# The last block's probabilities summed four steps at a time on VectorE, and the first layer's last value tile in two column halves

## The chip, the cores and the metric

One Trainium2 chip, all 8 NeuronCores, one image of the batch on each core; the cores do not talk to each other. The metric is the device time in microseconds of the slowest core, over repeated runs. Below, PE is TensorE, PEld its weight loads, DVE is VectorE, ACT is ScalarE, POOL is GpSimd.

## The reference, cut to what matters

Four attention layers follow one another on x of shape (8, 256, 32, 32), so 256 channels by 1024 pixels for one core. Layers 0 and 1 begin with a group norm; each adds its result to x.

```
def layer01(x):                                  # layers 0 and 1, other weights
    h = group_norm(x) * w + b                    # 32 groups, mean and variance over 8 channels x 1024 pixels
    q, k, v = Wq h + bq, Wk h + bk, Wv h + bv
    attn = softmax(q^T k * 256**-0.5, over keys)
    return x + Wp (v attn) + bp
def layer2(x):                                   # no norm, q and k of 32 channels
    return gamma * (v softmax(q^T k)) + x
def layer3(x):                                   # the last layer: 8 heads of 32 channels
    q, k, v = split(x^T w_proj + b_proj)
    attn = softmax(q k^T * 32**-0.5, axis=2)
    return (attn v) w_out + b_out + x
```

The softmax of the last layer needs, for each query and head, the sum of its exponentials over 1024 keys: the denominator. How these sums are made is what the larger part of the change is about.

## The kernel before, in words

The kernel is written engine by engine: each engine has its own list of instructions in a fixed order, and semaphores tie the lists together. Nothing is scheduled automatically, so the order in which the code is written is the order on that engine.

**The last layer** goes in 32 steps. Step s belongs to block n = s // 8 (a group of four heads and a chunk of 512 queries, four blocks in all) and to key tile s % 8. On PE a step is four score matmuls (`score3`, L732, one a head, 128 keys by 512 queries), then the four value matmuls of the step before (`weigh3`, L743), then in every second step four matmuls with a tile of ones (`add_denominators`, L750), which add up the exponentials over the 128 keys of a tile into the bank of denominators. Through step 19, row maxima for the next block (`row_max3`, L705 on PE, L1290 on DVE) are mixed in; from step 21 the scores have four PSUM banks in place of three.

ACT takes the exponentials of a step out of the score banks into one of five SBUF buffers (`exp3`, L984, four instructions of 128x512). The buffers are called, in the order of s % 5, `h`, `probs`, `raw23` (`raw` in the trace), `probs3a` and `probs3b`. Before exp3 writes a buffer, it waits until the step that held it five steps ago has been weighed and summed. At the first step of a block ACT also copies out the value sums of the block before (`copy_heads`, L990), for which `weigh3` of that step waits.

POOL adds the buffers of two neighbouring steps, 128x2048 each, into the first of them (`sum_pair`, L1074), so that one group of four ones-matmuls counts for two steps. It does this for the 15 pairs up to steps 28 and 29; the last two steps, 30 and 31, have a group of ones each. POOL also divides a finished block by its denominators (`divide_heads`, L1079), once DVE has turned them into reciprocals (`invert_denominators`: transpose L1315, reciprocal L1319, transpose L1321, spread over three steps of the next block). The last block is divided by DVE itself.

After step 31 PE does the first output projection (`project(0, 0)`, L772, which needs block 2 divided), then the groups of ones that are left, the last `weigh3`, and the other projections.

**The first layer's end.** `weigh(l, ch, mt, keys)` (L548, its matmuls are recorded at L392) multiplies the turned probabilities by the values for one chunk of 512 columns and one tile of 128 channels: 24 matmuls into one bank. DVE's `finish` (L1206) adds bank, bias and x, and `statistics` (L1106) takes the mean and variance of the new x for the next layer's group norm; `normalise` (L1111 and on) joins them. On PE, behind the last `weigh` of layer 0, stand the eight matmul records of `make_u_weights(1)` (L409), which wait for none of that, and then `group_mean(1)` (L456), which waits for the joined statistics.

## Time and profile before

| | |
|---|---|
| time, median of 3 runs | 352.18 us (351.81 to 352.85) |
| the profiled execution's own time | 352.14 us |
| its span on its slowest core (core 4) | 350.3 us; the cores lie between 349.2 and 350.3 us |
| lies around the span | 1.84 us |
| busy share of the span | PE 97%, PEld 67%, DVE 62%, ACT 48%, POOL 45% |
| granted TensorE clock, 304 to 338 us | 1.00 of full speed |

How to read it: the metric is the slowest core's time, which is the span and what lies around it. A busy PE counts overlapping records, so 97% says that it hardly ever lacked work, not that nothing can be saved on it. Which work ends last is read from the chain, in which each microsecond of the span is given to one instruction.

### The profile page before, as it was taken

The page shows a single profiled execution, that of the slowest core. Times are in us where ns is not written, and L with a number is a line of the kernel's source. Part 1 is how long each engine was busy: PE and PEld are TensorE (multiplying, and loading weights), DVE is VectorE, ACT ScalarE, POOL GpSimd, SP SyncE. Part 2 cuts the span into 40 slices and gives each one's busy share as a digit, 9 for nine tenths or more (in the row PEclk, how much of TensorE's full clock was granted, in tenths as well). Part 3 has the DMA queues.
Part 4 walks back from the last instruction along what each step waited for, and adds up shares of the span by engine and source line. Part 5 has one row for each costly group of instructions (what it writes and reads, how often), then busy time and mean ns, then how long its engine had stood idle before and what let it go on. Part 6 is the DMA issues. An engine that isn't in the chain of part 4 may idle for free.

```text
span 350.3 us, 4778 instructions; the slowest of 8 cores (349.2 to 350.3 us)
## 1 busy us (share of the span) xinstructions
PE 338.5 (97%) x1854; PEld 235.2 (67%) x1854; DVE 217.7 (62%) x353; ACT 168.0 (48%) x309; POOL 157.1 (45%) x95
## 2 busy tenths in 40 slices
PE   8999999999999999999799999999999999999994
PEld 6788887888888878878599767744445545333331
DVE  3375689454956894636975389498777877501032
ACT  1252555210725653324874314666554657588710
POOL 1111656300016563002892616467655567789920
PEclk9999999999999999999999999999999999999998
DMA  6830000000000000000000045568100000000002
GB/s 186 283 82 0 1 2 0 3 0 0 2 0 0 2 2 2 0 0 2 0 2 1 0 98 118 123 158 196 35 0 0 2 1 2 0 2 2 0 30 92
DMA packets 7239, 12.49 MB, mean 36 GB/s; under 512 B 1616, under 2 KB 2832, under 8 KB 7216
## 3 DMA queue, kind: packets, MB, share of 16 engines
q1 hardware_dynamic: 6736, 11.64, 12.4%
q0 software_dynamic: 192, 0.39, 0.5%
q8 instruction: 15, 0.25, 0.3%
q10 hardware_dynamic: 288, 0.15, 0.2%
q14 instruction: 8, 0.07, 0.1%
HBM read 4.80 MB, written 1.05 MB: 17 GB/s over the span
## 4 chain that ended last, share of the span: by engine, by line
PE 84%; DVE 11%; ACT 2%; issue 1%; ACTq 0%; DVEq 0%
PE banks L392 33%; PE banks L732 10%; PE banks L743 9%; PE banks L705 6%; PE banks L545 5%; PE banks L750 4%; PE banks L618 3%; DVE full_max L1195 2%; PE banks L772 2%; DVE row_max L1193 2%; DVE half_max L1290 2%; PE banks L666 2%; DVE turned L1201 1%; PE banks L476 1%; PE banks L417 1%; PE banks L668 1%
## 5 line engine op out<-in xcount | busy, mean ns | idle before, releaser
L1290 DVE TENSOR_REDUCE half_max<-banks 128x1 f32<-128x512 f32 x96 | 59.4, 680 | 20.0 <-PE banks L705 20.0
L392 PE MATMUL banks<-turned,v_hi 128*128 128x512 f32 (+1 forms) x224 | 62.4, 365 | 0.0
L1030 POOL TENSOR_TENSOR rden<-den,neg_one 128x1 f32<-128x1 f32 x24 | 13.0, 540 | 84.8 <-ACT probs L881 84.8
L732 PE MATMUL banks<-turned 97*128 97x512 f32 x128 | 48.3, 422 | 0.3 <-ACT h L984 0.3
L1032 POOL TENSOR_TENSOR probs<-probs,rden 128x1024 f32<-128x1024 f32 x24 | 45.4, 1894 | 1.9
L392 PEld LDWEIGHTS banks<-turned,v_hi 128*128 128x128 f32 x224 | 39.2, 189 | 6.4 <-issue 0.7
L732 PEld LDWEIGHTS banks<-turned 97*128 97x128 f32 x128 | 23.2, 189 | 27.7 <-issue 13.0
L392 PE MATMUL banks<-turned,v_lo 128*128 128x512 f32 (+1 forms) x112 | 40.3, 360 | 0.0
L881 ACT ACTIVATE probs<-banks,bias 128x1024 f32<-128x1024 f32 x24 | 26.8, 1116 | 28.1 <-DVE bias L1196 25.2
L705 PE MATMUL banks<-turned 96*128 96x512 f32 x96 | 39.7, 419 | 0.5 <-DVE half_max L1290 0.3
L1201 DVE TENSOR_TENSOR turned<-banks,turned 128x512 fp32r<-128x512 f32 x48 | 30.8, 683 | 13.2 <-ACT turned L887 13.2
L887 ACT ACTIVATE turned<-banks 128x512 fp32r<-128x512 f32 x48 | 26.2, 596 | 22.7 <-PE banks L545 22.6
L545 PE MATMUL banks<-ident_mean,probs 128*128 128x128 f32 x192 | 25.6, 275 | 1.6 <-DVE turned L1201 1.6
L392 PE MATMUL banks<-h_hi,u_hi 128*128 128x512 f32 x64 | 25.9, 404 | 0.0
L545 PEld LDWEIGHTS banks<-ident_mean,probs 128*128 128x128 f32 x192 | 21.8, 141 | 5.9 <-issue 3.6
L705 PEld LDWEIGHTS banks<-turned 96*128 96x128 f32 x96 | 18.1, 189 | 10.8 <-DVE half_max L1290 8.0
L392 PE MATMUL banks<-h_hi,u_lo 128*128 128x512 f32 x64 | 25.1, 392 | 0.0
L392 PE MATMUL banks<-h_lo,u_hi 128*128 128x512 f32 x64 | 25.0, 390 | 0.0
L1193 DVE TENSOR_REDUCE row_max<-banks 128x1 f32<-128x1024 f32 x16 | 19.6, 1222 | 7.0 <-PE banks L392 6.7
L392 PEld LDWEIGHTS banks<-turned,v_lo 128*128 128x128 f32 x112 | 21.1, 188 | 3.3
L1206 DVE SCALAR_TENSOR_TENSOR xa<-banks,o_b,xa 128x512 f32<-128x512 f32 x12 | 9.0, 750 | 21.5 <-PE banks L392 21.5
L1303 DVE TENSOR_REDUCE half_max<-banks 128x2 f32<-128x1024 f32 x16 | 18.5, 1216 | 5.3 <-PE banks L682 5.2
(177 smaller groups left out, 639.5 us busy)
## 6 DMA issues: line engine op xcount, KB each, us to landing
turned<-u_lo SPq DMA_DIRECT2D x24, 64.0 KB, 2.0
turned<-v_lo SPq DMA_DIRECT2D x12, 128.0 KB, 2.4
turned<-v_hi SPq DMA_DIRECT2D x12, 128.0 KB, 2.3
turned<-u_hi SPq DMA_DIRECT2D x18, 64.0 KB, 2.0
xa<-in_x SPq DMA_DIRECT2D x2, 512.0 KB, 5.7
raw<-in_w SPq DMA_DIRECT2D x4, 256.0 KB, 5.5
raw<-in_w SPq DMA_DIRECT2D x2, 512.0 KB, 6.9
out<-xa SPq DMA_DIRECT2D x4, 256.0 KB, 2.8
```

Source lines behind the costliest of these rows:

```text
L392: ins = mm(dst, lhs[i], rhs[j], start=first and n == 0, stop=last and n == 2)
L545: ins = nc.tensor.transpose(turn_bank(half)[:, j, :], probs[:, it % PB, tile(half * TCH + j)], ident)
L705: mm(max_bank(c), stacks[g][0][0:ST, ch, hd, tile(t)], stacks[g][1][0:ST, half, hd, :], start=True, stop=True).then_inc(max3_made, 1)
L732: mm(dst, stacks[g][1][0:ST + 1, jt // TCH, hd, tile(jt % TCH)], stacks[g][0][0:ST + 1, ch, hd, :], start=True, stop=True).then_inc(ring3_ ...
L743: ins = mm(banks[D * hd:D * (hd + 1), PV_BANK, :], v3[:, jt, (n // NCH * HG + hd) * D:(n // NCH * HG + hd + 1) * D], probs3[s % PB3][:, hd ...
L881: run(probs[:, it % PB, :], pair(2 * (it % 2)), ACT.Exp, bias=bias[:, it:it + 1], scale=SCALE_C if l < 2 else 1.0, accum_out=den[:, it:it ...
L887: run(turned_half(0, it, half), turn_bank(half), ACT.Copy).then_inc(turned_hi[l], 1)
L1032: tt(probs[:, it % PB, :], probs[:, it % PB, :], rden[:, it:it + 1].to_broadcast([P, N]), ALU.mult).then_inc(p_done[l], 1)
L1193: link(nc.vector.tensor_reduce(row_max[:, at], pair(2 * (it % 2)), AX_X, ALU.max))
L1201: tt(turned_half(1, it, half), turn_bank(half), turned_half(0, it, half).bitcast(F32), ALU.subtract).then_inc(turned_lo[l], 1)
L1290: nc.vector.tensor_reduce(half_max[:, n % 2, m // NCH, m % NCH:m % NCH + 1], max_bank(c), AX_X, ALU.max).then_inc(max3_done, 1)
L1303: nc.vector.tensor_reduce(of_heads[:, at:at + 2, t], banks[:, first:first + 2, :], AX_X, ALU.max).then_inc(first_done, 1)
```

## The change

In the last layer POOL sums pairs only for steps 0 to 19. From step 20 on, DVE does all sums. For steps 20 to 23 and 24 to 27 it adds the pair (`sum_pair`), adds that to the third step's buffer (`carry_pair`) and then the fourth step's (`sum_pair` again), so that one group of ones counts for four steps. For the last block's end it adds steps 28 and 29, then step 30 on top (`add_to_last_pair`); step 31 keeps a group of ones of its own. In all there are eight additions of 128x2048 on DVE in place of five on POOL, and 14 groups of ones in place of 17. POOL divides block 2 as soon as it can, with no sums left to do.

In the first layer the last value tile (`weigh(0, 1, 1)`) is made in two halves of 256 columns, in two banks, each with its own `finish` and its own statistics; the group norm joins three parts for that tile in place of two.

```
+QUADS = range(5, 7)
+QUAD_AT = 6
+ALONE_FROM = 5
...
+        def last_parts(l, ch, mt):
+            whole = (6 + mt, (0, TCH))
+            return [(6 + mt, (0, TCH // 2)), (LAST_BANK, (TCH // 2, TCH))] if l == 0 and ch == NCH - 1 and mt == CT - 1 else [whole]
...
+        SUMS = []
+        for _k in range(STEPS3 // 2 - 1):
+            if _k // 2 not in QUADS:
+                SUMS.append((2 * _k + SUM_AT, _k))
+            elif _k % 2:
+                SUMS.append((4 * (_k // 2) + QUAD_AT, _k))
...
-                    weigh(l, 1, 1, all_keys)
+                    for bank, tiles in last_parts(l, 1, 1):
+                        weigh(l, 1, 1, all_keys, tiles, bank)
...
             project(0, 0, range(NG))
-            denominators(STEPS3 // 2 - 2)
-            add_denominators(STEPS3 - 2, False, False)
+            denominators(len(SUMS) - 1)
...
                     if before % 2:
-                        act.wait_ge(sum3_done, before // 2 + 1)
+                        act.wait_ge(*pair_added(before // 2))
+                    elif carried(before // 2 + 1):
+                        act.wait_ge(sum3_dve, dve_adds(before // 2) + 1)
                     else:
-                        act.wait_ge(sum3_used, before // 2 + 1)
+                        act.wait_ge(sum3_used, sum_used(before))
...
-            for k in range(STEPS3 // 2 - 1):
+            for k in range(2 * ALONE_FROM):
                 sum_pair(k)
                 if k % (NT // 2) == 1 and k > 1:
                     divide_heads(k // (NT // 2) - 1)
+            divide_heads(BLK - 2)
...
             def finish(l, ch, mt):
+                for part, (bank, tiles) in enumerate(last_parts(l, ch, mt)):
+                    dve.wait_ge(acc_made[l], ch * CT + mt + 1 + part)
+                    at = slice(tiles[0] * P, tiles[1] * P)
+                    x_at = xa[:, mt, chunk(ch)][:, at]
+                    stt(out=x_at, in0=banks[:, bank, at], scalar=o_b[:, l, mt:mt + 1], in1=x_at,
+                        op0=ALU.add, op1=ALU.add).then_inc(x_new[l], 1)
+                    if len(last_parts(l, ch, mt)) > 1:
+                        dve.wait_ge(x_new[l], ch * CT + mt + 1 + part)
+                        nc.vector.bn_stats(stats[:, mt, ch + part, :], x_at).then_inc(stats_made, 1)
...
+            def carry_pair(q):
+                k = 2 * q + 1
+                dve.wait_ge(*pair_added(k - 1))
+                dve.wait_ge(pv3_made, 2 * k + 1)
+                third, pair_sum = (probs3[s % PB3].rearrange("p h n -> p (h n)") for s in (2 * k, 2 * k - 2))
+                tt(third, third, pair_sum, ALU.add).then_inc(sum3_dve, 1)
+                dve.wait_ge(sum3_dve, dve_adds(k) - 1)
+            def sum_pair(k):
+                dve.wait_ge(pv3_made, 2 * k + 1)
+                dve.wait_ge(ring3_free, ring("score", 2 * k + 1, HG - 1)[0] + 1)
+                both, other = (probs3[s % PB3].rearrange("p h n -> p (h n)") for s in (2 * k, 2 * k + 1))
+                tt(both, both, other, ALU.add).then_inc(sum3_dve, 1)
+            def add_to_last_pair(s):
+                k = STEPS3 // 2 - 2
+                dve.wait_ge(sum3_dve, dve_adds(k))
+                dve.wait_ge(ring3_free, ring("score", s, HG - 1)[0] + 1)
+                both, other = (probs3[i % PB3].rearrange("p h n -> p (h n)") for i in (2 * k, s))
+                tt(both, both, other, ALU.add).then_inc(sum3_dve, 1)
...
                 maxima = list(maxima_by(s))
+                if s % 4 == 0 and s // 4 - 1 in QUADS:
+                    carry_pair(s // 4 - 1)
+                for k in range(STEPS3 // 2 - 1):
+                    if alone(k) and s == 2 * k + 2:
+                        sum_pair(k)
+                if s == STEPS3 - 1:
+                    add_to_last_pair(STEPS3 - 2)
```

PE from the value matmuls of step 23 to those of step 27, before. `turned` stands for the scores, `raw` on the right for the values, `ones` for a group of ones:

```order
L743 MATMUL banks<-probs3a,raw 32x512 x4
L750 MATMUL banks<-h,ones 32x512 x4
L732 MATMUL banks<-turned 128x512 x4
L743 MATMUL banks<-probs3b,raw 32x512 x4
L732 MATMUL banks<-turned 128x512 x4
L743 MATMUL banks<-h,raw 32x512 x4
L750 MATMUL banks<-raw23,ones 32x512 x4
L732 MATMUL banks<-turned 128x512 x4
L743 MATMUL banks<-probs,raw 32x512 x4
L732 MATMUL banks<-turned 128x512 x4
L743 MATMUL banks<-raw23,raw 32x512 x4
L750 MATMUL banks<-probs3b,ones 32x512 x4
```

The same place of the changed kernel, whose lines are L772 for scores, L783 for values and L790 for ones:

```order
L783 MATMUL banks<-probs3a,raw 32x512 x4
L772 MATMUL banks<-turned 128x512 x4
L783 MATMUL banks<-probs3b,raw 32x512 x4
L772 MATMUL banks<-turned 128x512 x4
L783 MATMUL banks<-h,raw 32x512 x4
L790 MATMUL banks<-raw23,ones 32x512 x4
L772 MATMUL banks<-turned 128x512 x4
L783 MATMUL banks<-probs,raw 32x512 x4
L772 MATMUL banks<-turned 128x512 x4
L783 MATMUL banks<-raw23,raw 32x512 x4
L772 MATMUL banks<-turned 128x512 x4
```

The groups of ones on `h` (steps 20 and 21, in step 24) and on `probs3b` (steps 24 and 25, in step 28) are gone; the one on `raw23` stays in step 26 and now stands for steps 20 to 23.

DVE from the inversion of block 1 to that of block 3, before:

```order
L1319 RECIPROCAL rden_turned<-rden3 128x16
L1321 STREAM_TRANSPOSE rden3<-rden_turned 128x512
L1315 STREAM_TRANSPOSE rden3<-banks 128x512
L1319 RECIPROCAL rden_turned<-rden3 128x16
L1321 STREAM_TRANSPOSE rden3<-rden_turned 128x512
L1331 SCALAR_TENSOR_TENSOR xa<-banks,out_b,xa 128x512
L1315 STREAM_TRANSPOSE rden3<-banks 128x512
```

The same stretch of the changed kernel; L1402 is `sum_pair`, L1394 `carry_pair`, L1410 `add_to_last_pair`, L1369, L1373 and L1375 the inversion of block 2:

```order
L1402 TENSOR_TENSOR h<-h,probs 128x2048
L1394 TENSOR_TENSOR raw23<-raw23,h 128x2048
L1402 TENSOR_TENSOR raw23<-raw23,probs3a 128x2048
L1402 TENSOR_TENSOR probs3b<-probs3b,h 128x2048
L1369 STREAM_TRANSPOSE rden3<-banks 128x512
L1394 TENSOR_TENSOR probs<-probs,probs3b 128x2048
L1402 TENSOR_TENSOR probs<-probs,raw23 128x2048
L1373 RECIPROCAL rden_turned<-rden3 128x16
L1375 STREAM_TRANSPOSE rden3<-rden_turned 128x512
L1402 TENSOR_TENSOR probs3a<-probs3a,probs3b 128x2048
L1410 TENSOR_TENSOR probs3a<-probs3a,h 128x2048
L1385 SCALAR_TENSOR_TENSOR xa<-banks,out_b,xa 128x512
```

Eight additions now stand between the inversions, and the three parts of block 2's inversion stand among them: the reciprocal and the second transpose behind the fifth and sixth addition.

PE behind step 31, before:

```order
L772 MATMUL banks<-raw,out_w 128x512 x2
L750 MATMUL banks<-probs3a,ones 32x512 x4
L750 MATMUL banks<-h,ones 32x512 x4
L750 MATMUL banks<-probs,ones 32x512 x4
L743 MATMUL banks<-probs,raw 32x512 x4
L772 MATMUL banks<-raw,out_w 128x512 x6
```

And in the changed kernel, where L816 is the projection:

```order
L816 MATMUL banks<-raw,out_w 128x512 x2
L790 MATMUL banks<-probs3a,ones 32x512 x4
L790 MATMUL banks<-probs,ones 32x512 x4
L783 MATMUL banks<-probs,raw 32x512 x4
L816 MATMUL banks<-raw,out_w 128x512 x6
```

The group on `h` (step 30) is gone; the first of the two groups left now waits for DVE's eighth addition.

## Rows read from the trace of the kernel before

**Rows 1.** The page: shares of the span in the chain that ended last, by engine.

```profile
PE 84%; DVE 11%; ACT 2%; issue 1%; ACTq 0%; DVEq 0%
```

**Rows 2.** The chain in order of time, last layer: start us, length us, what.

```profile
313.60 1.14 PE banks L732 x4
314.74 0.99 PE banks L743 x8
315.73 0.86 PE banks L750 x8
316.59 1.12 PE banks L732 x4
317.72 0.99 PE banks L743 x8
318.71 1.12 PE banks L732 x4
...
334.05 1.92 PE banks L772 x4
335.97 2.71 PE banks L750 x24
```

**Rows 3.** The timeline, ACT in the last block: start us, busy us, what.

```profile
306.72 2.06 ACT L984 ACTIVATE probs<-banks 128x512 f32<-128x512 f32 x4 [1.48 <-PE banks L732]
314.15 2.06 ACT L984 ACTIVATE probs3b<-banks 128x512 f32<-128x512 f32 x4
316.07 0.63 ACT L990 ACTIVATE probs<-banks 128x512 f32<-128x512 f32 x1
327.36 2.06 ACT L984 ACTIVATE probs3b<-banks 128x512 f32<-128x512 f32 x4 [0.93 <-PE banks L732]
```

**Rows 4.** The timeline, DVE in the last block; in brackets the idle time before.

```profile
321.76 0.72 DVE L1315 STREAM_TRANSPOSE rden<-banks 128x512 f32<-128x512 f32 x1 [17.28 <-PE banks L750]
322.51 0.25 DVE L1319 RECIPROCAL rden_turned<-rden 128x16 f32<-128x16 f32 x1
322.80 0.71 DVE L1321 STREAM_TRANSPOSE rden<-rden_turned 128x512 f32<-128x512 f32 x1
336.01 0.75 DVE L1331 SCALAR_TENSOR_TENSOR xa<-banks,out_b,xa 128x512 f32<-128x512 f32 x1 [12.50 <-PE banks L772]
```

**Rows 5.** Groups of instructions by form on DVE: busy us, mean ns of one.

```profile
L1206 DVE SCALAR_TENSOR_TENSOR xa<-banks,o_b,xa 128x512 f32<-128x512 f32 x12 | 9.0, 750 | 21.5 <-PE banks L392 21.5
L1106 DVE BATCH_NORM_STATS2 stats<-xa 128x6 f32<-128x512 f32 x8 | 5.2, 688 | 4.8 <-DMA xa<-in_x 4.7
...
L1265 DVE TENSOR_TENSOR v_w_lo<-raw,v_w_hi 128x512 fp32r<-128x512 f32 x1 | 0.7, 685 | 0.0
...
L1263 DVE TENSOR_TENSOR qk_w_lo<-raw,qk_w_hi 128x384 fp32r<-128x384 f32 x1 | 0.6, 552 | 0.0
```

**Rows 6.** The timeline, POOL in the last block.

```profile
307.33 1.28 POOL L1079 TENSOR_TENSOR raw<-probs,rden 128x512 f32<-128x512 f32 x1
...
324.38 4.59 POOL L1074 TENSOR_TENSOR probs<-probs,raw 128x2048 f32<-128x2048 f32 x1 [0.50 <-ACT raw L984]
...
328.91 1.30 POOL L1079 TENSOR_TENSOR raw<-probs,rden 128x512 f32<-128x512 f32 x1
```

**Rows 7.** The timeline where layer 0 ends, PE and DVE.

```profile
83.62 1.91 PE L409 MATMUL banks<-raw 128*128 128x258 f32 x8
83.82 0.75 DVE L1206 SCALAR_TENSOR_TENSOR xa<-banks,o_b,xa 128x512 f32<-128x512 f32 x1 [3.97 <-PE banks L392]
...
85.67 0.30 PEld L456 LDWEIGHTS banks<-mv,dev_mean 128*128 128x128 f32 x2 [0.55 <-DVE mv L1111]
```

**Rows 8.** The chain, other places: matmul rows of 258, 512 and 256 columns.

```profile
13.61 1.86 PE banks L409 x8
...
70.14 13.66 PE banks L392 x60
...
161.87 1.43 PE banks L392 x12
```

More of the change, by code:

```diff
@@ L144, in col @@
             return small[:, at:at + width]
-        stats = sb("stats", [P, CT, NCH, 6])
+        stats = sb("stats", [P, CT, NCH + 1, 6])
         mv = sb("mv", [P, CT, 2])
@@ L326, in rows_copied, with sums_at, sums_through, sum_used @@
             return (ring3_free, ring("rows", n, 0)[0] + 1) if n else (rows_done, 1)
-        def sum_pairs(s):
-            return range((s - SUM_AT) // 2, (s - SUM_AT) // 2 + 1) if s >= SUM_AT and s % 2 == 0 else range(0)
+        SUMS = []
[4 more added lines that the diff above has]
+                SUMS.append((4 * (_k // 2) + QUAD_AT, _k))
+        def sums_at(s):
+            return [g for g, (at, _) in enumerate(SUMS) if at == s]
+        def sums_through(n):
+            return sum(k < (n + 1) * NT // 2 for _, k in SUMS)
+        def sum_used(s):
+            return [k for _, k in SUMS].index(s // 2) + 1
+        def carried(k):
+            return k % 2 == 1 and k // 2 in QUADS
+        def alone(k):
+            return k // 2 >= ALONE_FROM
+        def dve_adds(k):
+            return sum(carried(i) + alone(i) for i in range(k + 1))
+        def pair_added(k):
+            return (sum3_dve, dve_adds(k)) if alone(k) else (sum3_pool, k + 1)
         def stack(eng, n, of_group, done):
@@ L560, in weigh @@
                 for jt in keys:
-                    ins = mm3(banks[:, 6 + mt, at], halves(v_both, full, jt, tile(mt)), [turned[:, ch, part, jt, at] for part in range(2)],
+                    ins = mm3(banks[:, 6 + mt if bank is None else bank, at], halves(v_both, full, jt, tile(mt)), [turned[:, ch, part, jt, at] for part in range(2)],
                               jt == 0, jt == NT - 1)
-                if keys[-1] == NT - 1 and tiles[1] == TCH:
+                if keys[-1] == NT - 1 and (tiles[1] == TCH or len(last_parts(l, ch, mt)) > 1):
                     ins.then_inc(acc_made[l], 1)
@@ L751, in add_denominators, with denominators @@
                 return ins
-            def denominators(k):
-                n, at = k // (NT // 2), k % (NT // 2)
-                pe.wait_ge(sum3_done, k + 1)
-                if k == 0:
+            def denominators(g):
+                k = SUMS[g][1]
+                n = k // (NT // 2)
+                if g == 0:
                     pe.wait_ge(unit_full, qk_before(len(UNITS)))
-                if at == 0 and n:
+                first, last = g == 0 or SUMS[g - 1][1] // (NT // 2) < n, n < BLK - 1 and g + 1 == sums_through(n)
+                pe.wait_ge(*pair_added(k))
+                if g + 1 == len(SUMS):
+                    pe.wait_ge(sum3_dve, dve_adds(k) + 1)
+                if first and n:
                     pe.wait_ge(inverted, (DIVIDE_PARTS - 1) * (n - 1) + 1)
-                ins = add_denominators(2 * k, at == 0, at == NT // 2 - 1)
+                ins = add_denominators(2 * k, first, last)
                 ins.then_inc(sum3_used, 1)
@@ L811, in _ @@
                     weigh3(s - 1)
-                for k in sum_pairs(s):
-                    denominators(k)
+                for g in sums_at(s):
+                    denominators(g)
                 if jt == ROWS_AT and n + 1 < BLK:
@@ L1073, in sum_pair @@
                 both, other = (probs3[s % PB3].rearrange("p h n -> p (h n)") for s in (2 * k, 2 * k + 1))
-                tt(both, both, other, ALU.add).then_inc(sum3_done, 1)
+                tt(both, both, other, ALU.add).then_inc(sum3_pool, 1)
             def divide_heads(n):
@@ L1108, in normalise @@
             def normalise(l):
-                dve.wait_ge(stats_made, (l + 1) * CT * NCH)
+                dve.wait_ge(stats_made, (l + 1) * CT * NCH + l)
                 for t in range(CT):
-                    nc.vector.bn_aggr(mv[:, t, :], stats[:, t, :, :].rearrange("p a s -> p (a s)")).then_inc(mv_made[l], 1)
+                    parts = NCH + (l if t == CT - 1 else 0)
+                    nc.vector.bn_aggr(mv[:, t, :], stats[:, t, 0:parts, :].rearrange("p a s -> p (a s)")).then_inc(mv_made[l], 1)
                 dve.wait_ge(gmean_made, l + 1)
@@ L1203, in finish @@
             def finish(l, ch, mt):
-                dve.wait_ge(acc_made[l], ch * CT + mt + 1)
-                stt(out=xa[:, mt, chunk(ch)], in0=banks[:, 6 + mt, :], scalar=o_b[:, l, mt:mt + 1], in1=xa[:, mt, chunk(ch)],
-                    op0=ALU.add, op1=ALU.add).then_inc(x_new[l], 1)
+                for part, (bank, tiles) in enumerate(last_parts(l, ch, mt)):
[7 more added lines that the diff above has]
+                        nc.vector.bn_stats(stats[:, mt, ch + part, :], x_at).then_inc(stats_made, 1)
             def attend(l):
@@ L1267, in _ @@
                 finish(0, 1, t)
-                dve.wait_ge(x_new[0], CT + t + 1)
-                statistics(1, [t])
+                if t < CT - 1:
+                    dve.wait_ge(x_new[0], CT + t + 1)
+                    statistics(1, [t])
             normalise(1)
@@ L1309, in invert_denominators @@
                     if n < BLK - 1:
-                        dve.wait_ge(sum3_used, (n + 1) * (NT // 2))
+                        dve.wait_ge(sum3_used, sums_through(n))
                     else:
```

5 lines of the change are left out of this document (3 added, 2 removed).

## The prediction

> **What bounds the kernel now.** I read the chain that ended last, first as shares and then in order of time: PE holds 84% of it, DVE 11% [rows 1]. In the last block the chain is PE alone, piece after piece without a gap: score matmuls of a step 1.12 to 1.14 us, value matmuls 0.99, a group of ones 0.86 [rows 2]. So a step with ones takes 2.99 us (313.60 to 316.59) and one without 2.12 (316.59 to 318.71). A group of ones taken out there saves its 0.86, as long as what the next matmuls wait for is ready that much earlier. I then read the timelines of the three engines that must be. ACT needs 2.06 us for a step's exponentials [rows 3], just under PE's 2.12. DVE is nearly empty: before its transpose at 321.76 it idled 17.28 us, before the last layer's first output 12.50 [rows 4]. POOL's additions take 4.59 us [rows 6].
>
> **What is removed.** Three groups of ones: in step 24, in step 28, and one of the three behind the first projection, which take 2.71 us together, 0.90 each [rows 2]. With 0.86 each that is 3 x 0.86 = 2.58 us of PE time on the path. The two quads keep a group in steps 26 and 30.
>
> **The eight additions on DVE.** The trace has no DVE addition of 128x2048. Its nearest rows with both inputs in SBUF are 128x384 at 552 ns and 128x512 at 685 [rows 5]: 133 ns for 128 elements, 1.04 ns each, hence 685 + 1536 x 1.04 = 2280 ns, an estimate. The bounds are zero below and POOL's 4.59 us for the same addition [rows 6] above; I take 2.28, from the same engine. (Faster ones would change nothing below, slower ones are rival 3.) With 0.04 us from one instruction to the next that waits for it (rows 4: 322.76 to 322.80) I lay out the new times. PE's are those of before less 0.86 behind step 24 and less 1.72 behind step 28: scores of step 25 at 315.73, of 26 at 317.85, of 27 at 320.83, of 28 at 322.95, of 29 at 325.07, of 30 at 327.19, the projection at 334.05 - 1.72 = 332.33. Exponentials start 0.55 after their scores (313.60 to 314.15 [rows 2, 3]).
> First addition (steps 20, 21): the exponentials end at 306.72 + 2.06 = 308.78 [rows 3]; done at 311.1.
> Second (carry into 22): after the values of 22 at 313.60; done at 315.9. ACT wants that buffer at 316.27 by the scores, at 316.59 by its own queue, in which copy_heads stands from 316.07 and takes the 0.52 of an instruction's share of 2.06 [rows 3]. Free by 0.4 to 0.7.
> Third: done at 318.2; PE's ones for it stand at 319.97. Free.
> Fourth (24, 25): exponentials of 25 end at 316.59 + 2.06 = 318.65; done at 321.0. The transpose of block 2 follows, 0.72, to 321.7.
> Fifth (carry into 26): after the values of 26 at 322.95; done at 325.3. ACT wants the buffer at 327.36 - 1.72 = 325.64 [rows 3]. Free by 0.3, and the value matmuls that need that step stand 0.5 us behind it.
> Sixth: 327.6, needed at about 329.3. Then reciprocal and second transpose, 1.0 with the gaps [rows 4], to 328.6; POOL divides block 2 in 1.30 [rows 6], to 330.0, needed by the projection at 332.33.
> Seventh (28, 29): 328.6 to 330.9. Eighth (30): to 333.2; PE asks for it behind the projection, at 332.33 + 1.92 = 334.25 [rows 2]. Free by 1.05.
> All eight are then hidden, and cost nothing. If the cover is gone, four additions and 1.0 us stand in line from 322.95 to 334.25: (11.30 - 1.0) / 4, so up to 2.57 us each they are free, and every 0.1 us above costs 0.4. The small losses are where ACT now has three steps without ones beside it: 2.06 of 2.12, and copy_heads ends at 316.70 with the value matmuls of step 24, which wait for it, now due at 316.86 in place of 317.72 [rows 2, 3]. 0 to 0.2 us; I take nothing.
> POOL loses five additions; nothing but the division stands behind them on its queue. No DMA and no other queue is touched.
>
> **The last value tile in halves.** 24 matmuls of 512 columns go at 13.66 / 60 = 0.228 us, so 5.46; 48 of 256 columns at 1.43 / 12 = 0.119, so 5.72 [rows 8]. PE loses 0.26. DVE gains: from its start at 83.82 to the statistics' matmul at 85.67 are 1.85 us [rows 7], of which the last add (750 ns) and the statistics (688 ns) each get 256 columns shorter, some 0.27 by the same slope [rows 5], 0.54 in all; so the statistics would be ready at 85.67 + 0.26 - 0.54 = 85.39. But the eight records of L409 stand ahead of that matmul on PE. They begin at 83.62 + 0.26 = 83.88 and take 1.86 [rows 7, 8], to 85.74. PE is then late by 0.07 against 85.67. So this edit costs 0.07; its bounds are a loss of 0.26 (the whole extra PE time) and a gain of 0.28 (if PE could follow DVE).
>
> **Sum.** -2.58 + 0.07 = -2.51 us. The profiled execution took 352.14 (span 350.3 and 1.84 around it), so 349.63; the median of the runs is 0.04 higher, so 349.7.
>
> **Rival 1: DVE and POOL get in each other's way.** One pair overlaps: POOL's division of block 2 (from 328.6) and the seventh and eighth addition, all of which read two SBUF tensors. No row of this trace has such a DVE instruction beside a POOL one, and the first addition at 308.8 just misses the division that ends at 308.61 [rows 6]. If one had to stand still while the other runs, the seventh addition, issued directly behind the transpose, would go first, to 330.9. If the division goes next, to 332.2, it is in time for 332.33; the eighth addition then ends at 334.5, 0.25 late, and the gain is 2.26: inside my forecast. If the eighth goes first, the division ends at 333.2 + 1.3 = 334.5, the projection starts 2.2 late and the gain shrinks to 0.3: 351.8.
> The Trainium skill speaks for such a standstill (SBUF — State Buffer, Who interferes with whom): a VectorE instruction with two SBUF inputs contends with a GpSimd instruction that reads SBUF, and the later one is blocked until the other has finished. By that rule the time would be 349.9 or 351.8, as the division goes between the two additions or behind both; no run here shows it.
> I give the standstill with the division last 0.13.
>
> **Rival 2: ACT becomes the bound.** Against it: 2.06 against 2.12 us a step, and the ones that stay in steps 26 and 30 give it 0.86 each to catch up. For it: the two waits above are met by only 0.2 to 0.4 us. If both fail by half a microsecond and the quads' second halves also wait, about 1 us of the gain goes: 350.7. Chance 0.11.
>
> **Rival 3: slower than before.** The additions on DVE take as long as POOL's 4.59 us. Then the four in line from 322.95 end at 322.95 + 18.4 + 1.0 = 342.4 in place of 334.25, 8.1 us late, and the kernel comes out at about 349.7 + 8.1 = 357.8. It decides from (11.30 + 2.51 - 1.0) / 4 = 3.2 us an addition; from there on the change loses. DVE's rows at 384 and 512 elements say 2.28, and nothing near 3.2. Chance 0.04.
>
> **Rival 4: the ones were hidden.** If PE's chain only looks full and steps are paced by ACT, taking ones away moves the waits and the time stays at 352. The chain shows no ACT piece in the steps read, and 0.93 us of ACT idle time ahead of step 29 that ends with PE's scores [rows 3] speaks against it. Chance 0.03.
>
> **How the numbers follow.** Forecast, the additions hidden or late by a quarter microsecond, the halves between their bounds (352.2 - 2.58 - 0.28 = 349.3 at best): 349.2 to 350.2, chance 0.69. Rival 2 spreads from 350.2 to 351.3, 0.11. That makes 0.80, so the range is 349.2 to 351.3 and leaves out rivals 1, 3 and 4, which together hold 0.20. About 0.3% (1.06 us) is what a measurement of this kernel can tell from no change. Faster by more than that, below 351.1: the forecast and nearly all of rival 2, 0.79. Within it: rivals 1 and 4 and the rest of 2, 0.17. Slower: rival 3, 0.04.
>
> **What would show it.** In the profile after: 14 groups of ones, and steps 24, 25, 27, 28 and 29 at 2.12 us; eight DVE additions of about 2.28 us; no PE wait in the last block that names DVE, POOL or ACT; the first projection about 1.7 us and the last matmuls 2.5 us earlier, counted from the end of layer 0; at the end of layer 0 the statistics' matmul directly behind L409's, no longer waiting for DVE. Wrong would be: an addition above 2.57 us; POOL's division or the eighth addition much longer than 1.30 or 2.28 us; a PE gap ahead of the projection; gaps ahead of value matmuls that name ACT.

## The result, and the profile after

The changed kernel took 350.53 us, the kernel before 352.11 us beside it (medians of 16 runs each): a ratio of 0.9953, 95% interval 0.9936 to 0.9969, so 1.1 to 2.25 us faster. Run once more (e1), beside another set of the kernel before, it took 350.12 against 352.53: 0.9938, interval 0.9915 to 0.9961, about 2.2 us. It is faster, as forecast, inside the range of 349.2 to 351.3, outside its inner part of 349.2 to 350.2, and 0.8 us slower than the number I gave. One of the 16 runs (388.52 us), and a few in other sets, had the cores of a die slower and at a lower clock: the median times include them, the ratios and the spans below do not.

The page of the profiled execution is that of its slowest core, 7, with a span of 350.4 us; the other seven lie between 346.5 and 347.4. Core 7 is 2.9 to 3.4 us late already at the first of the changed places (its L448 at the end of layer 0 starts at 87.21 us, on the others between 83.80 and 84.33), so its times below are to be read as differences. First the page's chain by engine:

```profile
PE 83%; DVE 10%; DMA 3%; ACT 2%; issue 1%; SPq 0%; DVEq 0%; ACTq 0%
```

It is still PE's. The 3% of DMA are core 7's late input. Next the chain in order of time, from the scores of step 24 to the value matmuls of step 31 (start us, length us, what); L772 are scores, L783 values, L790 ones, L816 the projection:

```profile
317.39 1.14 PE banks L772 x4
318.53 1.00 PE banks L783 x8
319.53 1.13 PE banks L772 x4
320.65 1.06 PE banks L783 x8
321.71 1.31 PE banks L772 x4
323.02 0.99 PE banks L783 x8
324.01 0.86 PE banks L790 x8
...
336.37 1.91 PE banks L816 x4
338.28 1.91 PE banks L790 x16
340.19 0.86 PE banks L783 x8
```

Step 24 has lost its ones and takes 2.14 us in place of 2.99 [rows 2]; behind the projection stand 16 records of ones (1.91 us) where 24 stood (2.71). What I had not counted is the pair of steps 25 and 26: the values in step 25 take 1.06 where the others take 0.99, and the scores of step 26 take 1.31 where the others take 1.13. The timeline of ACT says why.

```profile
319.87 0.63 ACT L1035 ACTIVATE probs<-banks 128x512 f32<-128x512 f32 x1
320.35 2.12 ACT L1029 ACTIVATE h<-banks 128x512 f32<-128x512 f32 x4
322.26 2.17 ACT L1029 ACTIVATE probs<-banks 128x512 f32<-128x512 f32 x4
325.42 2.07 ACT L1029 ACTIVATE raw<-banks 128x512 f32<-128x512 f32 x4 [0.99 <-PE banks L772]
```

The copy of block 2's sums (L1035) and the exponentials of steps 25 and 26 now stand on ACT without a gap; only ahead of step 27, when a group of ones has stood beside it, does ACT have 0.99 us to spare. In between PE is held to ACT's pace. From the scores of step 20 to the projection PE takes 29.92 to 29.95 us on the eight cores, where it took 31.41 to 31.43 before: 1.49 less, of the 1.72 that two groups of ones are worth. So 0.23 us are lost here. The timelines of DVE and POOL where all eight additions lie (in brackets the idle time before, and what ended it):

```profile
312.69 2.29 DVE L1402 TENSOR_TENSOR h<-h,probs 128x2048 f32<-128x2048 f32 x1 [4.42 <-ACT u_w_lo L1012]
317.53 2.29 DVE L1394 TENSOR_TENSOR raw<-raw,h 128x2048 f32<-128x2048 f32 x1 [2.55 <-PE banks L783]
...
327.13 2.29 DVE L1394 TENSOR_TENSOR probs<-probs,probs3b 128x2048 f32<-128x2048 f32 x1 [1.47 <-PE banks L783]
329.45 2.29 DVE L1402 TENSOR_TENSOR probs<-probs,raw 128x2048 f32<-128x2048 f32 x1
...
331.94 0.71 DVE L1375 STREAM_TRANSPOSE rden<-rden_turned 128x512 f32<-128x512 f32 x1
332.58 2.25 DVE L1402 TENSOR_TENSOR probs3a<-probs3a,probs3b 128x2048 f32<-128x2048 f32 x1
334.86 3.26 DVE L1410 TENSOR_TENSOR probs3a<-probs3a,h 128x2048 f32<-128x2048 f32 x1
```

```profile
332.73 3.24 POOL L1124 TENSOR_TENSOR raw<-probs,rden 128x512 f32<-128x512 f32 x1 [20.33 <-DVE rden L1375]
```

Seven additions take 2.25 to 2.29 us; the eighth takes 3.26. POOL's division, 1.30 before [rows 6], takes 3.24. The three lie in a row: the seventh runs to 334.83, the division ends 1.14 later at 335.97, and the eighth ends 2.15 after that, at 338.12. PE's weight loads show what that cost:

```profile
336.29 0.30 PEld L816 LDWEIGHTS banks<-raw,out_w 128*128 128x128 f32 x2 [0.84 <-POOL raw L1124]
...
338.24 0.19 PEld L790 LDWEIGHTS banks<-probs3a,ones 128*32 128x32 f32 x8 [0.79 <-DVE probs3a L1410]
```

The projection is not late for POOL; the ones start 1.97 us behind its first matmul (336.30 to 338.27) where 1.91 is the pace without a wait (1.91 to 1.92 on all cores before and in e4, below). So PE lost 0.06 us here; on the other cores it is 0.07 to 0.11, in the middle 0.08.

The end of layer 0, on core 4 as in [rows 7]; L448 is what L409 was, L1256 and L1260 the add and the statistics of the second half, L495 the statistics' matmul (L456). Ahead of them is the first record of the last value tile, before and after:

```profile
78.17 0.61 PE L392 MATMUL banks<-turned,v_hi 128*128 128x512 f32 x2
```

```profile
78.13 0.40 PE L431 MATMUL banks<-turned,v_hi 128*128 128x256 f32 x2
...
83.89 1.90 PE L448 MATMUL banks<-raw 128*128 128x258 f32 x8
84.09 0.48 DVE L1256 SCALAR_TENSOR_TENSOR xa<-banks,o_b,xa 128x256 f32<-128x256 f32 x1 [1.93 <-PE banks L431]
84.61 0.43 DVE L1260 BATCH_NORM_STATS2 stats<-xa 128x6 f32<-128x256 f32 x1
...
85.43 0.39 PEld L495 LDWEIGHTS banks<-mv,dev_mean 128*128 128x128 f32 x2
```

The same place is not reached at the same time in two executions (L448 starts 0.11 us earlier to 1.19 later than L409, core by core without core 7), so lengths are what can be compared. The last tile takes PE 5.75 us on every core (here 78.13 to 83.89) where it took 5.45 (78.17 to 83.62), 0.30 more. The weight load no longer waits for DVE, and the matmul itself, which stands behind L448's last records, follows L448's start after 1.74 us (83.89 to 85.63) in place of 2.05 (83.62 to 85.67), 0.31 less. From the tile's start to the statistics' matmul it is 7.50 us in both kernels, on every core: the halves gained and lost nothing.

### The profile page after: what moved, and what is told of

The parts are those of the page before. It is cut to its first block, busy times and chain, and to the rows that moved or that the text cites. A ratio compares the mean times of both kernels' runs of the same rounds, so it can differ in the third digit from the quotient of the medians.

```text
span 350.4 us, 4787 instructions; the slowest of 8 cores (346.5 to 350.4 us)
## 1 busy us (share of the span) xinstructions
PE 338.4 (97%) x1854; PEld 237.8 (68%) x1854; DVE 237.8 (68%) x363; ACT 168.0 (48%) x309; POOL 136.2 (39%) x90
## 3 DMA queue, kind: packets, MB, share of 16 engines
HBM read 4.80 MB, written 1.05 MB: 17 GB/s over the span
## 4 chain that ended last, share of the span: by engine, by line
PE 83%; DVE 10%; DMA 3%; ACT 2%; issue 1%; SPq 0%; DVEq 0%; ACTq 0%
PE banks L431 33%; PE banks L772 10%; PE banks L783 9%; PE banks L745 6%; PE banks L584 5%; PE banks L790 3%; DMA xa<-in_x 3%; DVE full_max L1242 2%; PE banks L816 2%; DVE row_max L1240 2%; DVE half_max L1344 2%; PE banks L706 2%; PE banks L448 1%; DVE turned L1248 1%; PE banks L515 1%; PE banks L456 1%
## 5 line engine op out<-in xcount | busy, mean ns | idle before, releaser
L431 PE MATMUL banks<-turned,v_hi 128*128 128x512 f32 (+1 forms) x240 | 63.4, 353 | 0.0
L772 PE MATMUL banks<-turned 97*128 97x512 f32 x128 | 48.5, 422 | 0.3 <-ACT h L1029 0.3
L431 PEld LDWEIGHTS banks<-turned,v_hi 128*128 128x128 f32 x240 | 41.2, 189 | 5.9 <-issue 0.7
L772 PEld LDWEIGHTS banks<-turned 97*128 97x128 f32 x128 | 23.2, 188 | 28.2 <-issue 13.0
L431 PE MATMUL banks<-turned,v_lo 128*128 128x512 f32 (+1 forms) x120 | 41.7, 347 | 0.0
L584 PE MATMUL banks<-ident_mean,probs 128*128 128x128 f32 x192 | 26.6, 284 | 1.0 <-DVE turned L1248 1.0
L584 PEld LDWEIGHTS banks<-ident_mean,probs 128*128 128x128 f32 x192 | 22.9, 146 | 5.1 <-issue 2.8
L431 PEld LDWEIGHTS banks<-turned,v_lo 128*128 128x128 f32 x120 | 22.7, 189 | 2.9
L1256 DVE SCALAR_TENSOR_TENSOR xa<-banks,o_b,xa 128x512 f32<-128x512 f32 (+1 forms) x13 | 9.2, 709 | 20.8 <-PE banks L431 20.8
```

What stands on the lines that cost most here:

```text
L431: ins = mm(dst, lhs[i], rhs[j], start=first and n == 0, stop=last and n == 2)
L584: ins = nc.tensor.transpose(turn_bank(half)[:, j, :], probs[:, it % PB, tile(half * TCH + j)], ident)
L772: mm(dst, stacks[g][1][0:ST + 1, jt // TCH, hd, tile(jt % TCH)], stacks[g][0][0:ST + 1, ch, hd, :], start=True, stop=True).then_inc(ring3_ ...
```

## The experiments

All times are medians in us. Beside the kernel's own time stands the span of its middle core: the median over all eight cores of all its runs, less that of the kernel before in the same set. It leaves out the chance of which core is last, and resampling the runs moves it by 0.1 to 0.5. e1 to e4 ran on one chip, e5 to e8 on a second, e9 to e12 on a third, each set with its own runs of the kernel before. e5 and e6 are one run each, for the trace.

| | time | before beside it | ratio, 95% interval | middle core |
|---|---|---|---|---|
| e1 the changed kernel again | 350.12 | 352.53 | 0.9938, 0.9915 to 0.9961 | -2.2 |
| e2 sums only | 349.69 | 352.53 | 0.9924, 0.9895 to 0.9954 | -2.2 |
| e3 halves only | 351.94 | 352.53 | 0.9988, 0.9962 to 1.0014 | -0.15 |
| e4 DVE divides block 2 | 349.51 | 352.53 | 0.9926, 0.9898 to 0.9954 | -2.3 |
| e7 early division | 350.42 | 353.65 | 0.9923, 0.9899 to 0.9947 | -2.65 |
| e8 third group | 349.93 | 353.65 | 0.9908, 0.9869 to 0.9947 | -3.6 |
| e10 third group again | 349.25 | 352.35 | 0.9888, 0.9854 to 0.9922 | -3.4 |
| e12 third group, copy on DVE | 348.86 | 352.35 | 0.9885, 0.9852 to 0.9917 | -3.6 |
| e11 fourth group | 351.61 | 352.35 | 0.9955, 0.9932 to 0.9978 | -1.9 |
| e9 two more additions | 354.54 | 352.35 | 1.0045, 1.0020 to 1.0069 | +1.8 |

**e1, the changed kernel, unchanged.**

> The changed kernel once more, beside its parts. Theory (per core the change is worth 2.5 us, and the 1.6 us of the medians came from one late core in some runs): the median of the cores' spans is again 2.4 to 2.7 us below that of before, the time 1.4 to 2.7 below. Rival (the change itself is worth only 1.6 us, the first profile was lucky on seven cores): the median of the spans is only 1.3 to 1.9 below.

The two ratios agree within their intervals. The middle core is at -2.2 (-2.5 to -2.1): less than the 2.4 to 2.7 that was expected, more than the rival's 1.3 to 1.9. The sum below gives 2.27.

**e2, the sums without the halves**: the last tile is whole again.

```
-            return [(6 + mt, (0, TCH // 2)), (LAST_BANK, (TCH // 2, TCH))] if ... else [whole]
+            return [whole]
```

> Only the sums on DVE; the last value tile of layer 0 is whole again. Theory: sums are worth 2.58 us and the halves cost 0.07, so this is 0.0 to 0.2 us faster than the changed kernel, the chain through the last block is the same, and the matmul of the statistics waits for DVE again by some 0.1 to 0.2 us. Rival (the halves cost the missing 0.9 us): 0.7 to 1.1 us faster than the changed kernel.

The spans are those of e1 (middle core -2.2 in both). The time is 0.43 us lower than e1's, more than expected, and nearly all of that lies outside the spans (around the slowest core's span 1.8 us in place of 2.1).

**e3, the halves without the sums**: the hunks of `last_parts`, `weigh`, `finish` and `normalise` put into the kernel before.

> Only the last value tile in halves; the sums stay as before. Theory: within 0.3 us of the kernel before, the statistics' matmul stands directly behind the eight records of the weight product (1.74 us after their start instead of 2.05) but these start 0.25 to 0.28 later. Rival (halves cost 0.9): 0.7 to 1.1 us slower than before. Second rival (halves gain what DVE saves): 0.2 to 0.4 faster.

All of the gain that can be measured is the sums'. The halves are worth 0 to 0.35 us by the middle core. On every core of e3's trace the last value tile takes 5.75 us and the statistics' matmul follows the eight records after 1.74, as in the changed kernel: a gain of 0.00 up to there. The eight records start 0.30 later, not 0.25 to 0.28.

**e4, block 2 divided by DVE** behind its second transpose, so that POOL has nothing left to do.

```
-            divide_heads(BLK - 2)
...
+                    if n == BLK - 1 and jt - DIVIDE_AT == DIVIDE_PARTS - 2:
+                        divide_by_dve(n - 1)
```

> The changed kernel with the division of block 2 moved from POOL to DVE, behind its second transpose, so that POOL does nothing beside the last two additions. Theory (POOL's division and a DVE addition with two SBUF inputs stand still for each other): the eighth addition falls from 3.26 to 2.25 to 2.30 us; it ends at about the same time, since the division adds 0.7 on DVE; time within 0.2 us of the changed kernel. Rival (the eighth addition is long for another reason, such as its inputs or its place at the end): it stays at 3.2 to 3.3 us and the projections come 0.7 us later.

DVE's timeline on core 7:

```profile
330.35 0.69 DVE L1379 TENSOR_TENSOR raw<-probs,rden 128x512 f32<-128x512 f32 x1
330.96 2.29 DVE L1406 TENSOR_TENSOR probs3a<-probs3a,probs3b 128x2048 f32<-128x2048 f32 x1
333.28 2.29 DVE L1414 TENSOR_TENSOR probs3a<-probs3a,h 128x2048 f32<-128x2048 f32 x1
```

The eighth addition is back at 2.29 us, so the whole 0.97 was POOL's doing. The middle core is the changed kernel's within what can be told (-2.3 against -2.2), since only 0.06 to 0.11 of that had reached PE. The time is 0.6 us lower than e1's where 0.2 was expected; spans explain 0.3 of that (the slowest core's 347.7 against 348.0), and the time around them 0.2 (1.9 against 2.1).

**e5 and e6, a DVE instruction issued in the middle of POOL's sums**, in the kernel before: four times in steps 22 to 28, with one input in SBUF (e5) or two (e6).

```
+                if s in (22, 24, 26, 28):
+                    dve.wait_ge(x_new[2], NCH * CT)
+                    dve.wait_ge(pv3_made, s)
+                    x_part = xa[:, 0, 0:768]
+                    nc.vector.tensor_reduce(scratch[:, s:s + 1], x_part, AX_X, ALU.max)        # e5
+                    link(tt(scratch[:, :], x_part, x_part, ALU.add))                           # e6
```

> The kernel before, with four more DVE instructions in steps 22, 24, 26 and 28: a maximum over 768 columns of x, one input in SBUF, its result one column of a spare tile. Each is issued while POOL adds two buffers for 4.58 us. Theory (the standstill comes only where both instructions read two SBUF tensors): the four take about 0.9 us each wherever they fall, and POOL's sums stay at 4.58 us. Rival (any DVE instruction beside POOL is held up): the four last until POOL's sum ends, 2 to 4 us, or POOL's sums grow by about 0.9.

> The same place of the kernel before, but each of the four DVE instructions adds x to itself over 768 columns (two inputs in SBUF) into a spare tile. Theory: issued some 1 us after POOL's sum has begun, each is recorded until that sum ends, so for 2 to 4 us instead of the 0.95 it needs, and POOL's sums stay at 4.58. Rival (the long division and the long eighth addition of the changed kernel have another cause): the four take about 0.95 us each.

The second of the four in the timelines of core 1, first e5, then e6 (DVE, and under it the POOL sum beside it):

```profile
317.42 0.95 DVE L1356 TENSOR_REDUCE scratch<-xa 128x1 f32<-128x768 f32 x1 [4.16 <-PE banks L744]
...
315.72 4.59 POOL L1075 TENSOR_TENSOR raw<-raw,probs3a 128x2048 f32<-128x2048 f32 x1 [0.71 <-ACT probs3a L985]
```

```profile
317.04 3.67 DVE L1356 TENSOR_TENSOR scratch<-xa 128x768 f32<-128x768 f32 x1 [1.63 <-PE banks L744]
...
315.30 4.59 POOL L1075 TENSOR_TENSOR raw<-raw,probs3a 128x2048 f32<-128x2048 f32 x1 [0.71 <-ACT probs3a L985]
320.42 4.73 POOL L1075 TENSOR_TENSOR probs3b<-probs3b,h 128x2048 f32<-128x2048 f32 x1 [0.53 <-ACT h L985]
```

With one input all four take 0.95 us, with two 3.51, 3.67, 3.83 and 4.00. The one shown ends at 320.71, which is 0.82 after POOL's sum ends (319.89): its whole work comes then. It goes the other way too: POOL's next sum, issued at 320.42 while DVE's instruction runs until 320.71, takes 4.73, and the one after it, issued 0.44 ahead of DVE's end, 4.90; that POOL's sums stay at 4.58 was wrong. The theory holds: the later of the two stands still.

e5 and e6 differ in more than their inputs: e5's maximum writes one column, e6's addition 768. A DVE instruction with one SBUF input that writes 512 columns stands in e5 beside a POOL sum too, the second transpose of block 2:

```profile
328.79 0.71 DVE L1322 STREAM_TRANSPOSE rden<-rden_turned 128x512 f32<-128x512 f32 x1
...
325.93 4.60 POOL L1075 TENSOR_TENSOR probs<-probs,raw 128x2048 f32<-128x2048 f32 x1 [0.51 <-ACT raw L985]
```

It takes 0.71 us, as in the changed kernel with POOL idle (331.94, above). So writing many columns does not by itself bring the standstill.

**e7, inversion and division of block 2 on DVE in step 27**, where DVE idled 1.47 us ahead of the fifth addition (timeline above).

```
+                if n == BLK - 1 and jt == DIVIDE_AT:
+                    for part in range(DIVIDE_PARTS - 1):
+                        invert_denominators(n - 1, part)
+                    divide_by_dve(n - 1)
```

> The changed kernel, with the three parts of block 2's inversion and its division all on DVE in step 27, between the fourth and the fifth addition, where DVE idled 1.5 us; POOL does nothing from step 20 on. Theory: no addition above 2.30 us, the eighth ends 1.0 to 1.8 us before PE asks for it, and the time is that of the changed kernel within 0.2 us (350.1 beside a before of 352.5, ratio 0.993), since PE was late by only 0.07 us there. Rival (the standstill costs more than that on some cores): 0.3 to 0.6 us faster than the changed kernel, ratio 0.992 or less.

The eighth addition ends at 333.60 on core 0, and PE asks for it at 335.34: 1.74 us of room, at the upper end of what was expected. On every core the ones follow the projection's first matmul after 1.91 to 1.92 us again. The ratio (0.9923 against 0.9938) cannot tell the two theories apart.

**e8 and e10, a third group of four** on top of e7, steps 16 to 19.

```
-QUADS = range(5, 7)
+QUADS = range(4, 7)
...
-            return k // 2 >= ALONE_FROM
+            return k >= ALONE_FROM          # 9: DVE adds step 19 and all from step 20 on
```

> The kernel with the early division, and steps 16 to 19 summed into one group of ones too: POOL adds steps 16 and 17, DVE adds that to step 18 and then step 19 (two more additions, in 303.5 to 308.1 us, where DVE idled), POOL divides block 1 behind them. 13 groups of ones. Theory (a group of ones is worth its 0.86 us of PE while the additions are hidden): 0.7 to 0.9 us faster than the kernel with the early division, some 3.3 us faster than the kernel before, ratio 0.990 to 0.991. Rival (with four more microseconds of work without a gap ACT becomes the bound in steps 20 to 23, or exponentials wait for the carry): no gain over the early division, ratio 0.993.

> The kernel with the third group again, unchanged. Theory: 3.2 to 3.8 us faster than the kernel before (its cores were at 346.0 in the middle against 349.6 before and 346.95 with the early division), ratio about 0.990. Rival (that difference was scatter): ratio 0.993.

The middle core is 0.95 us (0.8 to 1.15) faster than in e7, with no more than the 0.86 of a group of ones to explain. The traces show that 0.86: from the scores of step 12 to the projection PE takes 57.36 to 57.42 us on the eight cores, in place of 58.22 to 58.27 in e7. In e10 it is 57.36 to 57.39, and the middle core is at -3.4, as expected. Block 1's division falls beside an addition here, and the standstill returns on POOL (core 0):

```profile
309.62 2.25 DVE L1407 TENSOR_TENSOR h<-h,probs 128x2048 f32<-128x2048 f32 x1
...
309.77 3.24 POOL L1124 TENSOR_TENSOR raw<-probs,rden 128x512 f32<-128x512 f32 x1 [8.68 <-DVE rden L1375]
```

It costs nothing: DVE's next addition waits for PE until 313.55 anyway.

**e11, a fourth group** on top of e8, steps 12 to 15, where DVE is taken up with row maxima; POOL adds step 15 once DVE has carried.

```
-QUADS = range(4, 7)
+QUADS = range(3, 7)
```

> The kernel with the third group, and steps 12 to 15 in one group of ones too: POOL adds steps 12 and 13, DVE adds that to step 14, POOL adds step 15. 12 groups of ones. Here DVE takes row maxima for PE: 2.48 us of them in each 3.5 us, so 2.29 more fit nowhere at once. Theory (the additions pay only where DVE has room): the maxima of step 16 start about 1.7 us later on DVE, PE waits about 1.4 us for a bank of maxima, and with the 0.86 of the ones the kernel is 0.3 to 0.8 us slower than with the third group. Rival (PE's lead over DVE takes up the delay): 0.7 to 0.9 us faster than with the third group.

On PE's timeline (core 0) the last maximum of step 16 stands waiting for DVE:

```profile
291.89 0.50 PE L745 MATMUL banks<-turned 96*128 96x512 f32 x1 [1.39 <-DVE half_max L1346]
```

Cores with a mean granted clock of 0.999 or more are 0.6 us slower than such cores of e10 (346.5 against 345.9): 1.39 lost, 0.86 gained, as worked out. But the middle core is 1.5 slower, for a reason nobody had expected. Stretches of 4 us on core 0, then on core 4 (us, busy time of PE, PEld, DVE, ACT and POOL, then PEclk, the granted clock):

```profile
288.00:292.00 4.00, 2.62 (x16) 1.36 (x8) 3.95 (x5) 2.29 (x5) 0.72 (x1) 1.00 0.00 0
292.00:296.00 4.00, 4.00 (x16) 2.40 (x17) 3.01 (x5) 2.12 (x4) 3.84 (x1) 0.71 0.00 0
296.00:300.00 4.00, 4.00 (x13) 1.48 (x13) 1.50 (x3) 1.24 (x3) 1.13 (x1) 0.50 0.02 4
```

```profile
288.00:292.00 4.00, 2.62 (x16) 1.55 (x16) 3.95 (x5) 2.06 (x4) 1.37 (x1) 1.00 0.00 0
292.00:296.00 4.00, 4.00 (x25) 1.86 (x18) 3.46 (x6) 2.56 (x5) 3.25 (x2) 1.00 0.02 4
```

Both cores lose the same 1.38 us of PE; behind it core 0 falls to half clock, 1.2 GHz, until after 300 us, and core 4 stays at 2.4. Of the other six only core 6 falls there. That the clock makes up the rest of the 1.5 is argued from counts: 61 of 88 cores in e11's runs have a mean granted clock of 0.995 or less, 15 of 40 in e10's; where in those runs it fell is not on record.

**e9, two more instructions of 128x2048 in DVE's line**, on top of e7 and ahead of the seventh addition.

```
+                            same = probs3[2 * k % PB3].rearrange("p h n -> p (h n)")
+                            for _ in range(2):
+                                link(tt(same, same, same, ALU.max))
```

> The kernel with the early division, with two more DVE instructions of 128x2048 ahead of the seventh addition (the maximum of step 28's buffer with itself, which changes no value). They test the break-even: in the kernel with the early division the sixth addition ends at 329.06 us on core 0, so these end at 333.6, the seventh addition at 335.9, the eighth at 338.2, and PE asks for it at 335.34. Theory (the line of additions is on the path as soon as it ends behind the projection): the ones wait 2.9 us for DVE, and the kernel is 2.8 to 3.0 us slower than with the early division, so about as slow as the kernel before or a little slower. Rival (the end of the last block is not set by PE's order, so the line has more slack than counted): less than 1 us slower.

PE on core 0, two stretches of it with their granted clock, and PE on core 7 in the same execution:

```profile
332.23 1.98 PE L816 MATMUL banks<-raw,out_w 128*128 128x512 f32 x4
337.22 1.70 PE L790 MATMUL banks<-probs3a,ones 128*32 128x512 f32 x8 [3.00 <-DVE probs3a L1414]
338.62 2.01 PE L790 MATMUL banks<-probs,ones 128*32 128x512 f32 x8
```

```profile
334.20:337.20 3.00, 0.02 (x1) 0.01 (x1) 2.97 (x3) 0.00 (x0) 0.00 (x0) 1.00 0.00 0
337.20:341.60 4.40, 4.38 (x24) 1.26 (x24) 1.43 (x3) 0.00 (x0) 0.00 (x0) 0.61 0.16 60
```

```profile
337.18 1.07 PE L790 MATMUL banks<-probs3a,ones 128*32 128x512 f32 x8 [3.01 <-DVE probs3a L1414]
338.04 1.07 PE L790 MATMUL banks<-probs,ones 128*32 128x512 f32 x8
```

The wait is 3.00 us where 2.9 was expected. The middle core is 4.45 slower than in e7 by the column, 4.15 (3.9 to 4.3) by the spans alone, 351.1 against 346.95 on two chips; not 2.8 to 3.0. Behind the wait the granted clock falls on core 0 to 0.61 for 4.40 us, and two groups of ones take 1.70 and 2.01 us in place of 1.06 and 1.04 (e7). Cores 1 to 3 fall too, cores 4 to 7 do not, behind the same wait. From the ones to the next projection the first four take 4.18 to 4.41 us, the others 2.71 as in e7: half clock costs 1.5 to 1.7 us on a core that falls.

**e12, the copy of block 2's sums on DVE** instead of ACT, on top of e8.

```
+                if s == (BLK - 1) * NT:
+                    dve.wait_ge(pv3_made, s)
+                    dve.wait_ge(heads_div, BLK - 2)
+                    nc.vector.tensor_copy(heads_raw, banks[:, PV_BANK, :]).then_inc(pv3_copied, 1)
```

> The kernel with the third group, with the copy of block 2's value sums (copy_heads, in step 24) on DVE between the second and the third addition instead of on ACT. In the changed kernel the scores of step 26 took 1.38 us in place of 1.20, held by ACT, which had just given 0.5 us to the copy. Theory (that is ACT's lateness behind the copy): the scores of step 26 take 1.20, DVE's copy of 0.7 us is taken up by the 0.41 of idle time ahead of the fourth addition and the room behind it, and the kernel is 0.1 to 0.2 us faster than with the third group. Rival (the copy on DVE comes later than ACT's and PE waits for it with the values of step 24): 0 to 0.5 us slower.

The copy, ACT at step 26 and the scores of step 26, core 0:

```profile
314.97 0.69 DVE L1439 COPY probs<-banks 128x512 f32<-128x512 f32 x1
...
316.80 1.19 PE L772 MATMUL banks<-turned 97*128 97x512 f32 x4
317.42 2.07 ACT L1029 ACTIVATE probs<-banks 128x512 f32<-128x512 f32 x4 [0.19 <-PE banks L772]
```

The scores take 1.19 us (1.37 in e8, core 0), and ACT waits for PE again. That the copy was the cause is shown by this row. Part of it comes back as the rival said: the values of step 24 now start behind DVE's copy, and step 25 takes 2.23 to 2.26 us in place of 2.18 to 2.20, so that 0.08 to 0.18 of the 0.23 are gained (from the scores of step 20 to the projection 28.93 to 28.99, 29.07 to 29.11 in e10). The 0.2 us of the middle core (0 to 0.4) is at the edge of what can be told. At 348.86 us this is the fastest kernel of the study, some 3.5 us under the kernel before.

## Why the prediction came true, and where it was off

**The three groups of ones: right.** The steps without ones take 2.12 to 2.14 us where nothing else holds them, and e8 adds a fourth group taken out for another 0.86 on PE (0.95, 0.8 to 1.15, by the middle core). Each is worth its 0.86 as long as the additions have room.

**The additions: right.** 2.29 us against the estimate of 2.28. The waits I had called free by 0.3 to 1.05 us name DVE at one place only, the eighth addition. The room and its price were tested by e9: two more instructions make 4.6 us of line, of which the 1.74 of room takes its part, and PE waits for the rest, 3.00. So rival 3 had the right mechanism and the wrong duration. Its price can be higher than I worked out: on the cores whose clock falls behind the wait, by another 1.5 to 1.7 us.

**Rival 1, the standstill: it happens, in its cheap form.** I gave it with the division between the two additions as 0.25 us late, inside the forecast; that order came, and the ones were 0.06 to 0.11 late. I took nothing for it in the sum, and gave the long division and the long eighth addition as signs of being wrong: both came, and cost no more than that. By the rule of the Trainium skill (SBUF — State Buffer, Who interferes with whom) the later of a VectorE instruction with two SBUF inputs and a GpSimd instruction that reads SBUF is blocked until the other has finished; the traces agree, with 3.24 for a division of 1.30 and 3.51 to 4.00 for e6's additions of 128x768, where e5's one-input maximum over as many columns took 0.95. The costly form, with the division behind both additions, came in neither profile of the changed kernel: the division stands waiting when the seventh ends, and the eighth is issued behind it.

**ACT's small loss, "0 to 0.2 us; I take nothing": mis-sized.** It is 0.23: 0.18 in step 26 (1.31 against 1.13) and the rest in step 25, which takes 2.18 to 2.20 in place of the 2.12 that I had listed. It is rival 2 in its smallest form: only where copy_heads stands ahead of two steps without ones.

**The halves: right within their bounds, and worth nothing.** PE loses 0.30 (0.26 worked out), add and statistics are 0.27 and 0.26 shorter (484 and 428 ns against 750 and 688). Counted from the start of the eight records, the matmul follows after 1.74 us in place of 2.05, on every core; 0.31 less the 0.30 is 0.00 within 0.01. I had said a loss of 0.07, because I let the matmul begin when all eight records end. Their ends are modelled: L495 starts at 85.63, before 83.89 + 1.90 = 85.79.

**The sum, and the 0.8 us.** With what the rows show it is -2.58 + 0.23 + 0.08 + 0.00 = -2.27; the middle core is at -2.2 (-2.5 to -2.1) in e1. The forecast's own span is 350.3 - 2.51 = 347.8; the slowest core's span is 348.0 in the middle of the first set's runs, 0.2 more, as the sum says. The step that failed is "1.84 around it", taken as fixed. The time around the span was 1.8 to 2.9 us in the runs of the changed kernel (median 2.1 in both sets), against 1.76 to 2.25 in those of the kernel before beside e1 (median 1.8): 0.3 more. In e2, e4 and e7 it was 1.76 to 1.95. Those kernels do the same sums, so the sums alone don't bring it. Nor does it belong to the changed kernel: it reached 2.5 in the kernel before beside e9 to e12, and 2.6 in e9. In the first set all seven runs with more than 2.2 had a second core within 0.4 us of the slowest one, but only one of the seven below 2.0 had; that points at the part that the other cores have in the time, and is not shown. What the cause is stays open, as no row lies outside the span. The last 0.3 or so I can't place: medians don't add up, and in three of the runs one core is 2 to 3 us behind all others. The execution profiled, 352.33 us, is one of these, with core 7.

**Where luck had a part.** The 350.53 us lie outside 349.2 to 350.2, which I gave 0.69. The range holds them by the stretch that I had added for rival 2, and ACT lost only 0.23 us, not the 1 us of that rival. The direction, the three groups and the additions came as worked out; that the number fell inside the range was in part chance. (e1's 350.12 lies in the inner part.)

## What to carry to other kernels

When a sum is moved to an idle engine, draw up its line against the moments at which the bound engine asks, and see what stands beside it: in this case a VectorE instruction with two SBUF inputs and a GpSimd one with two didn't overlap, and whichever came later waited (e6). Past the end of the helper's room the loss isn't the wait alone, since the matmuls behind a gap may run at half clock (four of eight cores in e9, two in e11). And the time around a span isn't quite fixed, so half a microsecond of a forecast can't be argued from spans alone.

## What the runs showed of the hardware that was not expected

- A PE wait of 1.38 us was followed by half clock on cores 0 and 6 of e11 and by none on the other six, in the same execution. A wait of 3.00 us in e9 was followed by half clock on cores 0 to 3 (0.61 over 4.40 us on core 0) and by full clock on cores 4 to 7. Where it fell, the next groups of ones and values took 4.18 to 4.41 us in place of 2.71.
- Three instructions of DVE and POOL ran in turn: a division that waited behind one addition ran ahead of the next, which had been issued 0.03 us after the first ended (334.83 to 334.86). It was so in both profiles of the changed kernel (the eighth addition 3.26 us, the division 3.24, in each). The wait stands in the length of the record, and not as idle time.
- The time around the span is no constant: 1.77 to 1.84 us in e2 and 1.81 to 1.95 in e4, 1.8 to 2.9 in the changed kernel, 1.76 to 2.5 in the kernel before. e4 differs from the changed kernel by one division moved, but the spread in the kernel before, whose division is POOL's as well, doesn't show that division to be the cause.
